# Splitting gathered expert rows before the transpose, and transposing both halves by DMA

### What is the reference?

```python
logits = xf @ Wg + bg
scores = jax.nn.softmax(logits, axis=-1)
top_s, top_i = jax.lax.top_k(scores, 1)
idx = top_i[:, 0]
sc = top_s[:, 0]
...
for e in range(n_experts):
    h = jax.nn.relu(xf @ W1[e] + b1[e]) @ W2[e] + b2[e]
    out = jnp.where((idx == e)[:, None], h, out)
out = out * sc[:, None]
```

### What does the change do?

For tiles 2 to 16 the split is made before the transpose: ScalarE writes the float16 high half of the normalised rows in natural layout, VectorE subtracts it for the low half, both into a buffer of two tiles that another stage has finished with. The sync queue then transposes each half, 128 x 512 float16, by DMA into the layout that layer one reads. TensorE's transposes, and the reads from PSUM behind them, remain for tiles 0 and 1 alone. A DMA waits until layer one of the tile two before has read its destination, and `high_f` waits until both DMAs of the tile two before have landed. `rows_f` waits for the low half of the tile two before.

```diff
+        xfh = bc[:, R_BV:R_BV + 2 * D].bitcast(F16).rearrange("p (s h n) -> p s h n", s=2, h=2)
...
+        f_t, f_nat_hi, f_nat_lo = sems("f_t0 f_t1"), *sems("f_nat_hi f_nat_lo")
...
@@ sync
             sp.dma_start(dram_rows[:, :, D:ROW], X[:, :, D:ROW]).then_inc(cols_out, 16)
+            for j in range(2, ET):
+                s = j % 2
+                sp.wait_ge(f_h, j - 1)
+                sp.wait_ge(f_nat_hi, j - 1)
+                sp.dma_start_transpose(xft[s][0], xfh[:, s, 0, :]).then_inc(f_t[s], 16)
+                sp.wait_ge(f_nat_lo, j - 1)
+                sp.dma_start_transpose(xft[s][1], xfh[:, s, 1, :]).then_inc(f_t[s], 16)
@@ tensor
             def layer1(j, s, e):
-                pe.wait_ge(f_xt, j + 1)
+                pe.wait_ge(f_xt, j + 1) if j < 2 else pe.wait_ge(f_t[s], 32 * (j // 2))
...
             for j in range(ET):
-                if j + 2 < ET:
-                    turn_f(j + 2, j % 2)
                 if j + 1 < ET:
                     layer1(j + 1, (j + 1) % 2, experts[j + 1])
                 layer2(j, j % 2, experts[j])
@@ scalar
+            def high_f(j):
+                if j >= 4:
+                    act.wait_ge(f_t[j % 2], 32 * (j // 2 - 1))
+                act.wait_ge(f_x, j + 1)
+                act.activation(xfh[:, j % 2, 0, :], xff[:, j % 2, :], ACT.Copy).then_inc(f_nat_hi, 1)
+
             def rows_f(j):
+                if j >= 4:
+                    act.wait_ge(f_nat_lo, j - 3)
                 act.wait_ge(row_in[j % 2], 16 * (j // 2) + 16)
...
             turned_f(1, 1)
+            high_f(2)
             relu_f(0, 0, experts[0])
             for j in range(ET - 1):
                 if j + 3 < ET:
                     rows_f(j + 3)
-                if j + 2 < ET:
-                    turned_f(j + 2, j % 2)
+                    high_f(j + 3)
@@ vector
+            def low_f(j):
+                dve.wait_ge(f_nat_hi, j - 1)
+                dve.tensor_tensor(xfh[:, j % 2, 1, :], xff[:, j % 2, :], xfh[:, j % 2, 0, :], ALU.subtract).then_inc(f_nat_lo, 1)
...
+            low_f(2)
             relu_f(0, 0)
             for j in range(ET + 1):
                 if j >= 1:
                     rows_out(j - 1, experts[j - 1])
-                if j + 2 < ET:
-                    turned_f(j + 2, j % 2)
+                if j + 3 < ET:
+                    low_f(j + 3)
                 if j >= 1:
                     rows_sum(j - 1)
```

### What does the profiler show before the change?

The page is one execution under the profiler, slowest core; times in us unless marked ns, Lnnn a source line. Parts: engine busy times, 40 slices in busy tenths (PEclk is TensorE's granted clock), DMA queues, the critical chain, the costliest instruction groups (busy, mean ns, idle before and its releaser), DMA issues.

```text
span 316.8 us, 6194 instructions
## 1 busy us (share of the span) xinstructions
PE 289.8 (91%) x2285; PEld 178.4 (56%) x2285; DVE 238.7 (75%) x485; ACT 168.8 (53%) x343; POOL 37.2 (12%) x42
## 2 busy tenths in 40 slices
PE   7799998999899999999999999999881989999990
PEld 2355545666465559455555556666450468777760
DVE  3987496788888859787887885558977348888881
ACT  2346576577544343467667795445232165666520
POOL 2001000000000000000000000000000354666432
PEclk9999999999999999999999999999997699999997
DMA  7911342012200002122322342228612243444400
GB/s 261 327 52 36 103 132 70 34 36 64 68 0 2 1 2 77 57 69 74 124 69 73 126 134 66 68 66 298 248 67 56 72 130 98 130 138 151 155 31 0
DMA packets 17310, 29.84 MB, mean 94 GB/s; under 512 B 3628, under 2 KB 8108, under 8 KB 17153
## 3 DMA queue, kind: packets, MB, share of 16 engines
q1 hardware_dynamic: 13232, 20.92, 20.0%
q0 software_dynamic: 2800, 7.30, 7.5%
q10 hardware_dynamic: 1248, 1.22, 1.3%
HBM read 24.25 MB, written 7.09 MB: 99 GB/s over the span
## 4 chain that ended last, share of the span: by engine, by line
PE 72%; DVE 14%; ACT 6%; issue 3%; DMA 2%; POOL 1%; ACTq 0%; DVEq 0%; POOLq 0%
PE ps L379 16%; PE ps L381 16%; PE ps L380 16%; PE ps L519 13%; DVE zone L1029 3%; PE ps L438 3%; ACT zone L725 2%; PE ps L665 2%; DVE zone L1119 2%; DVE small L1147 2%; PE ps L508 1%; DMA one<-edge_dst 1%; DMA two<-token_rows,small 1%; PE ps L396 1%; PE ps L603 1%
## 5 line engine op out<-in xcount | busy, mean ns | idle before, releaser
L379 PE MATMUL ps<-zone 128*128 128x512 f16 (+2 forms) x168 | 61.8, 368 | 1.9 <-DVE zone L1029 1.1
L381 PE MATMUL ps<-zone 128*128 128x512 f16 (+2 forms) x168 | 61.8, 368 | 0.0
L380 PE MATMUL ps<-zone 128*128 128x512 f16 (+2 forms) x168 | 61.8, 368 | 0.0
L356 POOL DMA_INDIRECT two<-token_rows,small x17 | 17.2, 1014 | 231.8 <-DVE small L1439 222.4
L519 PE MATMUL ps<-one,two 128*128 128x420 f16 (+1 forms) x240 | 44.2, 340 | 0.0
L1029 DVE SCALAR_TENSOR_TENSOR zone<-stage,zone 128x1024 f16<-128x1024 f32 x26 | 31.7, 1220 | 6.1 <-ACT zone L725 6.0
L1119 DVE TENSOR_TENSOR zone<-csh,zone 128x1024 f16<-128x1024 f16 (+1 forms) x60 | 35.8, 647 | 0.0
L519 PEld LDWEIGHTS ps<-one,two 128*128 128x128 f16 x240 | 23.5, 98 | 19.3
L840 ACT ACTIVATE qf<-qf,small 128x64 f32<-128x64 f32 x80 | 20.2, 335 | 18.4 <-DVE small L1194 18.4
L725 ACT ACTIVATE zone<-stage 128x1024 f16<-128x1024 f32 x26 | 27.3, 1050 | 0.1
L381 PEld LDWEIGHTS ps<-zone 128*128 128x128 f16 x168 | 16.4, 98 | 17.9
(11 more groups left out here) (191 smaller groups left out, 593.7 us busy)
## 6 DMA issues: line engine op xcount, KB each, us to landing
stage<-w SPq DMA_DIRECT2D x16, 512.0 KB, 3.9
token_rows<-X SPq DMA_DIRECT2D x5, 512.0 KB, 8.9
stage<-g SPq DMA_DIRECT2D x4, 512.0 KB, 4.8
one<-b2f SPq DMA_DIRECT2D x1, 2048.0 KB, 9.7
X<-x SPq DMA_DIRECT2D x1, 1024.0 KB
stage<-wk SPq DMA_DIRECT2D x2, 512.0 KB, 4.4
stage<-wv SPq DMA_DIRECT2D x2, 512.0 KB, 4.6
stage<-wq SPq DMA_DIRECT2D x2, 512.0 KB, 3.7
```

Of the source, the lines that this page charges most:

```text
L356: pool.indirect_dma_start(out=rb[:, j, :], out_offset=None, in_=token_rows, in_offset=bass.IndirectOffsetOnAxis(ap=token_i[:, j:j + 1], ax ...
L379: pe.matmul(o, lhs[0], rhs[0], start=start, stop=False)
L380: pe.matmul(o, lhs[0], rhs[1], start=False, stop=False)
L381: return pe.matmul(o, lhs[1], rhs[0], start=False, stop=stop)
```

### What were the times without the change?

| | |
|---|---|
| median of 3 runs | 318.83 us (318.81 to 319.21) |
| profiled execution | 318.61 us, its span 316.8 us |
| TensorE busy | 289.8 us, 91% of the span |
| VectorE busy | 238.7 us, 75% |
| ScalarE busy | 168.8 us, 53% |
| GpSimd busy | 37.2 us, 12% |
| mean granted clock of TensorE | 0.977 of full speed |
| DMA | 29.84 MB, mean 94 GB/s |
| chain that ended last | PE 72%, DVE 14%, ACT 6%, issue 3%, DMA 2% |

### What did the forecast say?

The prediction took TensorE to pace the expert stage, then its wait for two transposing DMAs: 3.67 us per tile instead of 3.07, a 9 us loss less a little at the ends, so 318.8 + 8 = 327 us, range 314 to 350.

### What happened to the run time?

The kernel now needs 4.7% more time.

The changed kernel takes 334.31 us (333.16 to 338.59, 4 runs) against 318.87 us (318.81 to 319.21, 4 runs): slower, with a ratio of 1.0467, 95% interval 1.0426 to 1.0508. One of the four executions, 338.59 us, was a slow one, which the ratio leaves out and without which the median is 333.3 us. The profiled execution has a span of 331.4 us against 316.8 us.

The account below looks back on a forecast made before the run.

Parts of the forecast that it names:

- What TensorE gives up: Expert stage, TensorE: four float32 transposes, 0.44 us of each 3.07 us tile, go away for 15 of the 17 tiles.
- The wait and its price: Before layer one: two transposing DMAs land in 6.0 us against 3.92 us of cover; the stage loses 15 x 0.60 = 9 us.
- The term that was too small: layer one: Layer one in the two-tile DMA loop: taken at 1.34 us, so two tiles take 6.0 + 1.34 us, 3.67 us each.
- The next limit: Expert stage: VectorE limits next at 2.70 us per 3.07 us tile, so the gain is at best 15 x 0.37 = 5.5 us.
- the case that the wait would vanish: Expert stage: the DMA pair overlaps and lands inside 3.9 us; pace 2.7 to 2.9 us, time about 315 us.
- The fast side of the range: Whole kernel: times down to 314 us, faster than the 318.8 us before; chance of faster 0.30.
- The sum: Whole kernel: 318.8 + 8 = 327 us, the 9 us stage loss less a little at its start and end.

### Why the forecast of a slower kernel was right, and where its steps missed

**Main cause.** The kernel is 15.4 us slower (334.3 against 318.9 us) because TensorE now waits in a loop: layer one of a tile ends, a pair of DMAs into its operand buffers is issued and lands, layer one of the tile two later starts. In the loop read from the trace the pair took 5.88 us, where TensorE had 3.9 us of other work to cover it. The pace went from 3.04 to 3.93 us per tile. Without TensorE's wait, with the same DMAs in flight into buffers that nobody reads, the pace was 3.15 us and the kernel took 323.4 us. With four buffers in place of two, and nothing else changed, it took 326.7 us. With plain DMAs of the same bytes in place of the transposing ones, which issue faster, it took 322.9 us.

**What TensorE gives up: right.** The forecast took four float32 transposes, 0.44 us together, off TensorE's path in 15 tiles. TensorE ran 60 matmuls fewer (2,225 against 2,285), and the two engines that split the halves kept their busy time (VectorE 239.1 us against 238.7 us, ScalarE 169.3 us against 168.8 us).

**The wait and its price: right in kind, right in size partly by luck.** The forecast put two landings of 3 us each, one after the other, 6.0 us, against 3.92 us of TensorE's other work. In the loop read from the trace it was 5.88 us, though made up otherwise: 1.20 us to issue the first, 1.26 us to issue the second, and about 3.4 us for that one to land. The two landings overlap; it is the issue on the sync queue that does not, and the forecast had no term for the issue. One error made up for the other. Plain DMAs of the same bytes between the same buffers issue in 0.47 and 0.59 us and brought the kernel to 322.9 us, so about 11 us of the loss belong to the transposing kind. The Trainium skill (Advanced Engine Details and Errata, X-Bar Transpose (TRN2)) states that "TRN2 transpose DMAs are as fast as regular DMAs". At 128 KB in this place the two kernels do not bear that out, 334.3 us with transposing DMAs against 322.9 us with plain ones, and the measurement decides.

**The term that was too small: layer one.** The forecast closed its loop with layer one at 1.34 us, its time while TensorE never stopped, and so came to (6.0 + 1.34) / 2 = 3.67 us per tile. Behind a wait layer one takes 2.0 to 2.2 us. The reading that fits is that its short matmuls then come one by one to a TensorE that has nothing queued; no run tests that by itself. Over the 15 tiles layer one's issue took 1.79 us on average against 1.28 us. As the loop holds one layer one per two tiles, that is 0.26 us per tile, or 3.8 us over the 15, as large as the gap between the forecast 3.67 us and the measured 3.93 us per tile. One of the 15 was slow by its clock as well (below). Three things show that the wait goes with it and not the transposing DMAs: with plain DMAs layer one behind a wait took 2.07 us; with transposing DMAs in flight and no wait for them it issued in about 1.3 us in every tile; and in the kernel before, with no transposing DMA at all, its first layer one after 1.48 us of idle time issued over 1.95 us.

**The next limit: wrong.** The forecast named VectorE, 2.70 us per tile, as the limit once TensorE was relieved, and from it took the case that the wait would vanish, at about 315 us. No run with both transposing DMAs came there. With nobody reading them a tile took 3.15 us. With four buffers, the split one tile earlier and gathers ten tiles ahead it took 3.23 us and the kernel 322.4 us. With one of the two DMAs left out that last kernel took 317.9 us; in its best five tiles, 2.69 us each, TensorE was busy all the time and VectorE for 93% of it, so that VectorE was not shown to be the limit even there. The pair of DMAs loads the DMA engines and the sync queue so much that gathers (landing after 4.9 us instead of 3.5 us) and scatters (4.6 us instead of 2.7 us) come late; which of the two fills first stays open. With plain DMAs gathers landed after 4.8 us, so this load is not peculiar to the transposing kind. With both DMAs none of these kernels came below the 3.04 us of the kernel before over the 15 tiles, though TensorE had given up 0.44 us; only behind the last gather did six tiles take 2.89 us each. The fast side of the range was therefore closed by more than the wait.

**The sum.** 327 us was forecast and 334.3 us measured, inside 314 to 350. Of the missing 7 us about 4 us are the slower layer one and 1.4 us a stage that starts later. The rest is not added up, but the forecast also had no term for TensorE's clock, and two places show it. After a stop of 3.2 us that ended at 304.3 us the granted clock was 0.50 until 306.8 us, the lower of the two levels (1.2 GHz), and layer one issued over 2.43 us, where it took 1.9 to 2.1 us behind a wait at 1.00. After a stop of 1.65 us that ended at 264.3 us it was 0.50 from 266.4 to 268.6 us, and layer two issued over 2.14 us instead of 1.08 us.

### What carries over to other kernels?

When an engine's work is moved to DMA, write down the loop that frees and refills the buffer: issue of every DMA in it, landing of the last, and the consumer's own time after a stop, divided by the number of tiles that the buffers hold. Here 5.9 us of DMA stood against 3.9 us of cover. More buffers hide the wait only if the transfers that feed the same loop keep their lead, and then the total DMA load, gathers and scatters included, is the next floor.

### What did the runs show of the hardware?

- A transposing DMA of 128 x 512 float16 took 1.20 us (first of a pair) and 1.26 us (second) to issue on the sync queue, as medians, and up to 2.04 us in this kernel; a plain one of the same size 0.47 and 0.59 us, and up to 1.74 us. A pair made about 1,088 packets under 512 B.
- 24 short matmuls (128 columns) issued over 1.28 us in every tile of the kernel before from 262 us on, where TensorE never stopped, and over 1.9 to 2.1 us behind a wait, both at a granted clock of 1.00; three times they took 1.69 to 1.94 us with no idle time shown in front of them. At 0.50, behind a wait, it was 2.43 us.
- Gathers of 256 KB landed after 3.5 us at a DMA share of 0.37, after 4.8 us at 0.63 with plain DMAs beside them, after 4.2 us at 0.66 with one transposing DMA per tile, and after 4.9 us at a share of 1.09 with two.
